# The order of work where the second attention hands over to the last network, on four engines

**Profile.** The page is one execution under the profiler, slowest core; times in us unless marked ns, Lnnn a source line. Parts: engine busy times, 40 slices in busy tenths (PEclk is TensorE's granted clock), DMA queues, the critical chain, the costliest instruction groups (busy, mean ns, idle before and its releaser), DMA issues.

```text
span 405.0 us, 10887 instructions
## 1 busy us (share of the span) xinstructions
PE 377.2 (93%) x3697; PEld 296.0 (73%) x3699; DVE 241.0 (60%) x1045; ACT 179.7 (44%) x565; POOL 145.6 (36%) x347
## 2 busy tenths in 40 slices
PE   5899989989998998999999999989999999999796
PEld 2544656666564698999999978867777788777695
DVE  3567878877888542223235537875457666666444
ACT  2336756666674732323251632102245545544453
POOL 1367877787778510000020051040023333333210
PEclk9999999999999999999999999999999999999999
DMA  6600000000294114344434400000000000000002
GB/s 205 248 17 6 11 15 9 10 9 15 56 287 145 42 41 121 127 144 157 145 106 142 152 6 2 0 2 2 0 2 2 1 2 2 2 2 0 2 26 80
DMA packets 19031, 23.69 MB, mean 59 GB/s; under 512 B 3074, under 2 KB 10914, under 8 KB 18978
## 3 DMA queue, kind: packets, MB, share of 16 engines
q1 hardware_dynamic: 17826, 21.83, 17.2%
q10 hardware_dynamic: 1152, 1.18, 0.9%
HBM read 21.96 MB, written 1.05 MB: 57 GB/s over the span
## 4 chain that ended last, share of the span: by engine, by line
PE 63%; issue 15%; DVE 9%; POOL 7%; ACT 3%; DMA 1%; POOLq 0%; SPq 0%; DVEq 0%; ACTq 0%
PE ps L568 15%; PE ps L448 7%; PE ps L465 7%; PE ps L575 7%; PE ps L637 6%; DVE nsh L928 5%; POOL rs L1259 4%; PE ps L1321 3%; POOL qk L1252 2%; PE ps L555 2%; PE ps L547 2%; PE ps L622 2%; PE ps L459 1%; DVE nmh L928 1%; DMA kt<-in_kt 1%
## 5 line engine op out<-in xcount | busy, mean ns | idle before, releaser
L928 DVE CUSTOM_DVE_ANT_0 nsh<-causal,ps 128x128 f32<-128x128 f32 x256 | 55.9, 283 | 13.6 <-PE ps L448 12.4
L981 DVE TENSOR_TENSOR hid<-gel,ps 128x512 f32<-128x512 f32 x32 | 22.0, 688 | 58.5 <-ACT gel L823 57.2
L823 ACT ACTIVATE gel<-ps 128x512 f32<-128x512 f32 x32 | 19.1, 597 | 62.7 <-PE ps L568 62.7
L765 ACT ACTIVATE pth<-ps 128x512 f32<-128x512 f32 x64 | 34.6, 596 | 20.4 <-PE ps L453 20.4
L383 POOL TENSOR_SCALAR_AFFINE_SELECT pth<-pth 128x512 f32<-128x512 f32 x64 | 39.2, 637 | 9.8 <-ACT pth L765 9.8
L448 PE MATMUL ps<-kbd,qkr 32*128 32x512 f32 x128 | 36.1, 639 | 2.6 <-DVE nmh L928 1.4
L1252 POOL TENSOR_TENSOR qk<-rtm 128x256 f32<-128x256 f32 x16 | 11.6, 725 | 66.4 <-DVE rtm L1522 66.4
L568 PE MATMUL ps<-xx,ewi 128*128 128x128 f32 x256 | 31.9, 278 | 1.8 <-issue 1.7
L568 PE MATMUL ps<-xx,swi 128*128 128x128 f32 x256 | 31.7, 277 | 1.5 <-DVE hid L981 1.5
L637 PE MATMUL ps<-we,sc 128*128 128x128 f32 x256 | 32.8, 281 | 0.0
L568 PEld LDWEIGHTS ps<-xx,ewi 128*128 128x128 f32 x256 | 29.8, 192 | 3.7 <-issue 3.7
(11 more groups left out here) (187 smaller groups left out, 863.2 us busy)
## 6 DMA issues: line engine op xcount, KB each, us to landing
ewi<-in_ewi SPq DMA_DIRECT2D x32, 256.0 KB, 2.9
ewo<-in_ewo SPq DMA_DIRECT2D x16, 256.0 KB, 3.5
mk<-in_masks SPq DMA_DIRECT2D x16, 64.5 KB, 1.9
vs<-in_v SPq DMA_DIRECT2D x16, 64.0 KB, 1.8
out_dram<-fin SPq DMA_DIRECT2D x8, 128.0 KB, 1.8
xx<-in_xt SPq DMA_DIRECT2D x1, 768.0 KB, 4.4
kt<-in_kt SPq DMA_DIRECT2D x1, 768.0 KB, 6.1
wsub<-in_wsub SPq DMA_DIRECT2D x1, 516.0 KB, 4.5
```

The source lines that it names most:

```text
L765: act.activation(pth[:, m % 2, HQ * g:HQ * (g + 1), :], turned_bank(m, g).rearrange("p (j q) -> p j q", j=HQ), ACT.Exp, scale=-1.0).then_i ...
L928: ins = dve.tensor_tensor_reduce(nsh[:, g % 2, j, :], causal[:, :], bank[3 + g % 2][:, j * P:(j + 1) * P], 1.0, -3 * NEG, ALU.add, ALU.min ...
L981: dve.tensor_tensor(hid[:, t % 2, w, :], gel[:, w, :], room[2 * w + 1], ALU.mult).then_inc(b_hid[w], 1)
```

**Old kernel.**

| what | value |
|---|---|
| median time of the kernel | 406.69 us |
| the profiled execution: its time / its span | 406.77 us / 405.0 us |
| TensorE matmul busy | 377.2 us (93%) |
| VectorE, ScalarE, GpSimd busy | 241.0, 179.7, 145.6 us |
| TensorE busy from 372 to 377 us / 377 to 382 / 382 to 387 | 3.89, 4.37, 4.54 of 5 us |
| TensorE busy from 387 to 392 us / 392 to 397 | 5.00, 5.00 of 5 us |
| TensorE busy from 397 to 405 us | 3.99 of 8 us |
| granted TensorE clock, 367 to 397 us / 397 to 405 us | 1.00 / 0.92 |

**Reference program.**

```python
# retention, per batch n
o = retention(q, k, v)                      # from q k^T times decay, times v
o = rmsnorm(o, gn_weight) * silu(x @ Wg)
x = x + o @ Wo
# last network, per batch
y = x @ weight[subject_id].T + bias[subject_id]
h = relu(y @ w1.T + b1)
out = float_quantize(float_quantize(h, 4, 3) @ float_quantize(w2, 4, 3).T
                     + float_quantize(b2, 5, 10), 5, 10)
x = x + out
```

**Change tried.** On TensorE, `select(1)` and `widen(0)` go ahead of `retained(15)`, and each later `widen` goes about one place earlier against the rest of the retention. In the second half `narrow(2)` and `narrow(3)` stand together, and `narrow(4)` stands ahead of `widen(7)` rather than behind it. VectorE, ScalarE and GpSimd get lists in a matching order; on GpSimd `selected(2)` and `selected(3)` come ahead of the last power. `f_h` is now raised twice per `widen`, after two of its four chunks and after all, and `quantized` waits for each half by itself. The work done is the same.

```diff
@@ gpsimd
+            if n == LAST:
+                selected(2)
+                selected(3)
             if is_in(n):
                 ge(pool, e_ss, n + 1)
...
-        for g in range(2, PAIRS):
+        for g in range(4, PAIRS):
             selected(g)
@@ tensor
             for c in range(FC):
                 ins = pe.matmul(hidden_bank(g, c), load["w1f"][:, c, :], ysb[:, g % 2, :], start=True, stop=True)
-            ins.then_inc(f_h, 1)
+                if c % 2 == 1:
+                    ins.then_inc(f_h, 1)
...
         select(0)
+        select(1)
+        widen(0)
         retained(LAST)
-        select(1)
+        select(2)
         turn_retained(LAST - 1)
-        widen(0)
+        widen(1)
+        select(3)
         project_back(LAST - 1)
-        select(2)
-        widen(1)
+        widen(2)
         turn_result(LAST - 1)
+        select(4)
         turn_retained(LAST)
-        select(3)
-        widen(2)
+        widen(3)
         project_back(LAST)
-        select(4)
-        widen(3)
+        select(5)
+        narrow(0)
         turn_result(LAST)
-        narrow(0)
-        for g in range(1, PAIRS):
-            if g + 4 < PAIRS:
-                select(g + 4)
-            if g + 3 < PAIRS:
-                widen(g + 3)
-            narrow(g)
+        widen(4)
+        narrow(1)
+        select(6)
+        widen(5)
+        narrow(2)
+        narrow(3)
+        select(7)
+        widen(6)
+        narrow(4)
+        widen(7)
+        narrow(5)
+        narrow(6)
+        narrow(7)
@@ scalar
         def quantized(g):
-            act.wait_ge(f_h, g + 1)
             ge(act, f_o, g - 3)
             for c in range(FC):
+                if c % 2 == 0:
+                    act.wait_ge(f_h, 2 * g + c // 2 + 1)
                 ins = act.activation(hq[:, g % 4, c, :], hidden_bank(g, c), ACT.Relu, bias=load["b1f"][:, c:c + 1], saturate=False)
...
+        load.wait(act, "quantized")
+        quantized(0)
         square(LAST)
         turned_retained(LAST - 1)
-        load.wait(act, "quantized")
-        quantized(0)
+        quantized(1)
         turned_result(LAST - 1)
-        quantized(1)
+        quantized(2)
         turned_retained(LAST)
-        quantized(2)
+        quantized(3)
         turned_result(LAST)
-        for g in range(3, PAIRS):
+        for g in range(4, PAIRS):
             quantized(g)
@@ vector
-            ge(dve, f_h, g - 1)
+            ge(dve, f_h, 2 * (g - 1))
...
         decayed(LAST)
+        biased(0)
         gated(LAST - 1)
-        biased(0)
         biased(1)
         squares(LAST)
-        added(LAST - 1)
         biased(2)
         gated(LAST)
         biased(3)
+        added(LAST - 1)
+        biased(4)
         added(LAST)
         dve.wait_ge(e_x, B)
-        biased(4)
+        biased(5)
         dve.wait_ge(on.f_q, 2)
         finished(0)
-        for g in range(1, PAIRS):
-            if g + 4 < PAIRS:
-                biased(g + 4)
+        finished(1)
+        biased(6)
+        finished(2)
+        finished(3)
+        biased(7)
+        for g in range(4, PAIRS):
             finished(g)
```

**After the run.** About level: a run takes 0.44% less time than it did.

The changed kernel takes 404.65 us (median of 22 runs, 402.53 to 406.70); the kernel before, timed beside it, takes 406.36 us (median of 22, 405.13 to 410.45). The ratio is 0.9956, 95% interval 0.9939 to 0.9972: 1.8 us faster, between 1.1 and 2.5 us.

What follows compares the result with a forecast made beforehand. TensorE was taken to bound the kernel from 374 us to the last widening, VectorE after it. Savings of 1.4 us at three stops, 0.35 us and 0.1 us at the end sum to 1.9 us: 404.8 us, range 404.0 to 405.9.

Steps and rivals of the forecast that it cites:

- TensorE's stops at the seam: Between the first selection and the last widening: three idle times, 2.11 us in all, of which 1.4 us would go.
- The first two stops: 1.02 us ahead of the last retention falls to about 0.5 us; 0.63 us for GpSimd's third-pair copy, 0.6 us goes.
- The third stop: TensorE's wait for ScalarE's copy of a turned result: a selection now fills it, 0.15 of 0.46 us stay.
- 1.4 us of the 2.1 us: Saving claimed between the first selection and the last widening, from the three TensorE idle times together.
- the end: After the last widening: three finishes instead of four gain 0.35 us, and halved signals 0.1 us.
- the narrowing moved ahead of the last widening: Fifth narrowing: one finish fewer behind the widening saves 0.82 us, delaying it costs 0.46 us, gain 0.35 us.
- the halved signals: Rounding can start earlier, but finishes cover the last rounding anyway; given 0.1 us.
- cover the last rounding anyway: After the last widening: three finishes on VectorE hide ScalarE's last rounding, so halved signals get only 0.1 us.
- The strongest way to a loss: Batch 15's late power and gating delay the fourth biasing; TensorE idles 2.5 us before two widenings: 407.3 us; slower, chance 0.04.

**Why the prediction was right, and where it was not.**

The forecast was 404.8 us (404.0 to 405.9), faster with chance 0.82; measured were 404.65 us, against 406.36 us for the kernel before (ratio 0.9956, interval 0.9939 to 0.9972). The ratio's interval runs from 0.28 to 0.61% faster, so the forecast of over 0.3% is likely met and not certain. The saving was added up to 1.9 us; the touched stretch shows 2.39 us and the medians, with their scatter, 1.7 us. That the forecast time lies 0.15 us from the measured one is in part luck: it was counted from 406.69 us, the median of three runs, where 22 runs gave 406.36 us, and both parts of the sum were off, one too small and one too large.

**Main cause, forecast rightly: TensorE's stops at the seam, where the last batches of the attention and the first pairs of the network interleave, are nearly gone.** In the kernel before TensorE stood still three times between the first selection and the last widening, 1.02, 0.63 and 0.46 us, 2.11 us together. After the change one stop of 0.35 us is left, because other work that is ready now stands where TensorE waited. With the order of the seam alone, signals and end as before, the stretch from the first selection to the last finish fell from 28.55 to 26.49 us, 2.06 us of the 2.39 us that the whole change gives.

**The first two stops hung on the engines named; the third was not tried by itself.** For the first stop the forecast named VectorE's gating: with the gating alone put back ahead of the first biasing, TensorE stood still 1.09 us instead of 0.35 us and the stretch grew by 0.74 us. For the second it named GpSimd: with its copies of the third and fourth pairs' matrices alone put back behind the last power, TensorE stood still 2.92 us. The copies' place is thus worth more in the new order than in the old, where the same lateness showed as 0.63 us, because the new order wants them 4.06 us behind the first selection and not 6.23 us. The third stop, put down to ScalarE's copy of a turned result and for which 0.15 us were forecast to stay, shows 0.02 us of idle, but the turn behind it still takes 0.41 us, as after a stop.

**Step that was mis-sized: what the seam gives, "1.4 us of the 2.1 us".** It gave 2.05 us (from the first selection to the last widening's end 24.81 us before and 23.21 us after, plus the 0.45 us narrowing that now stands in this part). Recorded idle accounts for 1.76 us (2.11 less 0.35); the prediction allowed the first stop 0.5 us where 0.35 us stayed, and its own times (a selection done at 375.2 us, the widening from 375.5 us) gave 0.3 us. The rest is a cost that recorded idle leaves out: the first group behind a stop is longer than in the flow. Counted to the end of the group, the last retention took 1.08 us behind its stop and 0.84 us in the flow, a selection 0.71 and 0.50 us, a pair of turns 0.41 and 0.22 us, a widening 1.97 and 1.73 us. That is 0.64 us for the three stops before and 0.43 us for the two places left after, so 0.21 us more: 1.97 us of 2.05 us are accounted for. The Trainium skill, "TensorE: Matmul & The Clock Gate", section "Step-by-step: what each phase is for", says that the drain of one matmul overlaps the fill of the next, and that an isolated matmul can't hide its drain; the 0.19 to 0.24 us behind each stop agree with that in direction. That the drain is their cause no run shows, and TensorE's ends in a profile are modelled.

**Step that was credited wrongly: the end.** The prediction gave 0.35 us to the narrowing moved ahead of the last widening and 0.1 us to the halved signals, since three finishes on VectorE "cover the last rounding anyway": 0.45 us. The end gave 0.34 us (0.79 us less behind the last widening, 0.45 us more ahead of it), and not for that reason. With the end's new order alone the stretch lost 0.10 us, and with the halved signals alone nothing (28.56 for 28.55 us). With whole signals three finishes do not cover the last rounding: it starts behind the last widening, takes 1.57 us and holds the last narrowing back 0.77 us. Taking the halved signals out of the changed kernel cost 0.23 us. So the new order makes ScalarE's last rounding the bound and wins 0.10 us; the halves, worth nothing in the old order, take that bound off again and win 0.23 us more.

**The strongest way to a loss did not come about.** It was that the power and the gating of batch 15 come late and hold the fourth biasing back on VectorE, at 407.3 us. That gating ended 7.4 us behind the first selection and the biasing 7.9 us; the widening that needs it started at 10.1 us. The slack was 2.2 us, forecast 2 us. How little separates it from a loss is seen in the kernel with GpSimd's copies late: two entries left late in one list made it 0.5% slower than the kernel before (interval 0.07 to 1.0%).

**What to carry to other kernels.**

When an engine's ordered list at a seam has short stops, price each as its recorded idle plus the refill behind it (here about 0.2 us more on TensorE), and move only work that its neighbours' lists can deliver: here VectorE's place was worth 0.74 us and GpSimd's 4.55 us, 1.48 us of them by a lower clock behind the stop. Ask of each shortened tail which engine bounds it next; here signalling a result by halves was worth nothing while VectorE's finishes covered the rounding behind it, and 0.23 us once the order exposed that rounding. Where runs scatter by more than the change, compare the stretch that the change touches in the traces, beside the times of all runs.

**What the runs showed of the hardware that was not expected.**

With GpSimd's copies put back behind the last power, a stop of 2.92 us on TensorE cost 4.55 us. TensorE stood still from 382.34 to 385.26 us; the granted clock was 1.00 from 383 to 384 us and 0.87 on average from 384 to 385 us, so it fell while the engine still stood. Behind the stop it stood at 0.50, that is at 1.2 instead of 2.4 GHz, and was at 1.00 again in the window from 389 us (0.50 from 385 to 387 us; 0.71, a mean of the two levels, from 387 to 389 us); the work behind the stop took 1.48 us longer. The stops of 1.09 us and less left it at 2.4 GHz. The Trainium skill, "TensorE: Matmul & The Clock Gate", section "What's actually happening", says that the lower level is the default and that TensorE's activity releases the higher one; these windows agree.

The part ahead of the change scatters by more than the change is worth. In one trace each of eight kernels with the same work and order up to there, the first selection started at 372.27 us (after), 372.70, 374.07 (before), 374.18, 377.14, 377.33, 377.47 and 378.13 us. A part of it is seen at the start of the program. The first 20 us of the kernel after, in windows of 10 us (stretch: its length, then TensorE, weight loads, VectorE, ScalarE, GpSimd busy; granted clock, DMA share, GB/s):

```profile
0.00:10.00 10.00, 7.58 (x24) 2.88 (x25) 3.45 (x11) 2.70 (x6) 1.55 (x7) 1.00 0.80 242
10.00:20.00 10.00, 8.64 (x48) 4.80 (x48) 5.91 (x35) 3.56 (x18) 4.44 (x13) 1.00 0.61 217
```

The same of the kernel with only the seam in the new order:

```profile
0.00:10.00 10.00, 6.25 (x17) 2.26 (x17) 3.45 (x11) 1.97 (x4) 1.55 (x7) 0.88 0.64 189
10.00:20.00 10.00, 9.28 (x42) 5.62 (x42) 2.42 (x10) 3.14 (x15) 3.22 (x9) 0.78 0.55 184
```

The second moved less in its first 10 us (189 for 242 GB/s), its TensorE was busy 6.25 instead of 7.58 us and then had a granted clock of 0.78 instead of 1.00, and it reached the first selection 4.87 us later. In its timeline the first weight load that reads an input (`kt`) waited 2.92 us for that input's transfer and started at 7.86 us; in the kernel after it started at 6.21 us, 1.65 us earlier. What makes one execution's loads slower than another's was not tried.
